# A Swin block kernel on one core: 16 turns of a hardware loop, or all 128 units written out

**Profiler page.** One profiled execution on the slowest core, in us unless ns is written; L12 is line 12 of the kernel. 1 busy time (PEld: TensorE's weight loads), 2 busy tenths in 40 slices (PEclk: granted clock), 3 DMA queues, 4 the chain that ended last, 5 costly groups with the idle time before them and its releaser, 6 DMA issues.

```text
span 4554.3 us, 211911 instructions
## 1 busy us (share of the span) xinstructions
PE 4201.6 (92%) x88985; PEld 3155.2 (69%) x88985; DVE 3761.9 (83%) x8676; ACT 3025.4 (66%) x4390; POOL 2701.0 (59%) x3362
## 2 busy tenths in 40 slices
PE   3999999999999999999999999999999999999998
PEld 0676777777777776776777677676776777677676
DVE  2788888888888888888888888888888888888886
ACT  0676666667667666666667667666766766666665
POOL 0655656656566565665665665665665656566565
PEclk9999999999999999999999999999999999999999
DMA  2010110111010110110101101101101101011011
GB/s 55 13 28 25 28 28 25 27 28 26 26 28 26 26 28 25 28 27 25 28 25 28 28 24 28 28 24 28 28 24 28 27 25 27 26 28 27 25 28 27
DMA packets 50785, 123.17 MB, mean 27 GB/s; under 512 B 19195, under 2 KB 20315, under 8 KB 49451
## 3 DMA queue, kind: packets, MB, share of 16 engines
q1 hardware_dynamic: 45586, 107.88, 9.1%
q10 hardware_dynamic: 4234, 1.22, 0.1%
HBM read 57.36 MB, written 51.69 MB: 24 GB/s over the span
## 4 chain that ended last, share of the span: by engine, by line
PE 77%; issue 10%; DVE 7%; ACT 4%; ACTq 1%; POOL 0%; DMA 0%; DVEq 0%; POOLq 0%
PE GB L920 19%; PE GB L912 12%; PE AT L878 9%; PE GB L823 8%; DVE probs L663 6%; PE GB L833 5%; PE PV L892 5%; PE GB L903 4%; PE AT L855 4%; PE AT L874 3%; PE AT L866 3%; ACT L548 3%; PE GB L816 2%; ACT gT L548 1%; ACTq L492 1%
## 5 line engine op out<-in xcount | busy, mean ns | idle before, releaser
L443 POOL TENSOR_SCALAR xn<-X,moments,rstd 112x128 f32<-112x128 f32 x1813 | 1413.3, 794 | 27.7 <-POOL rstd L436 27.7
L541 ACT ACTIVATE probs<-probs 113x784 f32<-113x784 f32 x1024 | 877.7, 857 | 576.4 <-DVE probs L663 564.2
L663 DVE TENSOR_TENSOR probs<-AT,bias 113x784 f32<-113x784 f32 x1024 | 948.5, 967 | 340.2 <-PE AT L878 335.5
L672 DVE TENSOR_REDUCE mneg<-AT 113x16 bf16<-113x784 f32 x1028 | 945.2, 961 | 210.4 <-PE AT L866 182.5
L428 POOL TENSOR_TENSOR divided<-by_query,inv 128x112 f32<-128x112 f32 x1026 | 367.8, 379 | 1050.2 <-DVE inv L699 1050.2
L920 PE MATMUL GB<-w,gT 128*112 128x128 f32 x7280 | 863.1, 276 | 8.9 <-issue 3.0
L912 PE MATMUL GB<-h2T,w 128*128 128x448 f32 (+1 forms) x2080 | 799.5, 521 | 43.9 <-ACT gT L548 28.6
L920 PEld LDWEIGHTS GB<-w,gT 128*112 128x112 f32 x7280 | 809.9, 177 | 35.4 <-issue 23.7
L436 POOL TENSOR_TENSOR rstd<-vareps,minus_half 112x7 f32<-112x7 f32 x259 | 388.8, 1501 | 744.8 <-DVE vareps L656 731.1
L548 ACT ACTIVATE gT<-GB,bias 128x448 f32<-128x448 f32 (+1 forms) x1040 | 578.3, 586 | 73.2 <-PE GB L912 51.9
L912 PEld LDWEIGHTS GB<-h2T,w 128*128 128x128 f32 x2080 | 373.8, 193 | 326.8 <-ACT gT L548 124.3
(11 more groups left out here) (62 smaller groups left out, 5170.8 us busy)
## 6 DMA issues: line engine op xcount, KB each, us to landing
X<-in_x SPq DMA_DIRECT2D x262, 112.0 KB
out_dram<-X SPq DMA_DIRECT2D x256, 112.0 KB
X<-in_x SPq DMA_DIRECT2D x262, 84.0 KB
out_dram<-X SPq DMA_DIRECT2D x256, 84.0 KB
first_hot<-k_hot SPq DMA_DIRECT2D x2, 1200.5 KB
vb<-k_hot SPq DMA_DIRECT2D x2, 384.5 KB
w<-in_L_conv_fc_w ACTq DMA_DIRECT2D x2, 256.0 KB
bias_scratch<-vb SPq DMA_DIRECT2D x2, 150.1 KB, 2.8
```

What stands on the lines that cost most here:

```text
L443: last = pool.tensor_scalar(dst[:, t, :], src[:, t, :], moments[i][:, t, 0:1], rstd[i][:, t:t + 1], ALU.subtract, ALU.mult)
L541: nc.scalar.activation(tile, tile, ACT.Exp).then_inc(probs_ready, 1)
L663: dve.tensor_tensor(probs[g % 2][0:ROWS_USED, strips, cols].rearrange("p r (w c) -> p r w c", c=PAIR), AT[0:ROWS_USED, strips, cols].rearr ...
L672: dve.tensor_reduce(mneg[g % 2][:, 2 * p:2 * p + 2, 0:2 * GW], AT[0:ROWS_USED, 2 * p:2 * p + 2, 0:SLOT].rearrange("p r (a k) -> p r a k", ...
```

**Starting point.**

- time, median of 3 runs: 4553.94 us
- time of the profiled execution: 4556.24 us
- its span: 4554.3 us
- its mean granted TensorE clock: 0.988
- TensorE matmul busy (88985 matmuls): 4201.6 us, 92%
- TensorE weight load busy: 3155.2 us, 69%
- VectorE busy: 3761.9 us, 83%
- ScalarE busy: 3025.4 us, 66%
- GpSimd busy: 2701.0 us, 59%
- chain that ended last: PE 77%, issue 10%, DVE 7%, ACT 4%
- instructions in the span: 211911

**Computes.**

```python
h = roll(layernorm(x), (-3, -3))                      # per 7x7 window, N = 49 tokens
q, k, v = split(windows(h) @ qkv_w + qkv_b)           # 16 heads of 8
attn = einsum('bhnd,bhmd->bhnm', q * 8 ** -0.5, k) + rel_bias + shift_mask
ow = einsum('bhnm,bhmd->bhnd', softmax(attn), v)
x = x + roll(unwindow(ow @ proj_w + proj_b), (3, 3))
out = x + gelu(layernorm(x) @ fc1_w + fc1_b) @ fc2_w + fc2_b
```

**Modification.** The hardware loop goes on every engine. The program is written out for all 128 units (16 pairs of 8) as one straight line, TURNS is 1, and s is the Python integer 0: every wait has a constant, and every transfer a fixed address. SyncE's loop and its address registers go, and its waits ahead of transfers no longer add to a semaphore of their own behind each. The order of the work on each engine and its operations stay.

```diff
--- before.py
+++ after.py
@@ -42,7 +42,9 @@
 SCALE = HD ** -0.5
 TOK = 2 * IMG
 BUFS = 4
-UNITS = 8
+PER_PAIR = 8
+BODY = 16
+UNITS = BODY * PER_PAIR
 UTOK = TOK * WS
 NWIN = 2 * IMG // WS
 GROUPS, ROWS = 4, 4
@@ -136,10 +138,11 @@
 def swin_program(nc, x, norm1_g, norm1_b, qkv_w, qkv_b, rel_bias_table, proj_w, proj_b, norm2_g, norm2_b,
                  fc1_w, fc1_b, fc2_w, fc2_b, k_perm, k_ident, k_hot, k_mask, k_rows16, k_turn16, k_spread, k_select,
                  k_parts, out):
-    NS = x.shape[0] // 2
+    PAIRS = x.shape[0] // 2
+    TURNS = PAIRS // BODY
     (before, n_before), (inside, n_inside), (after, _) = general_bank_plan()
     UG = UNITS * GROUPS
-    LAST = NS * UG
+    LAST = TURNS * UG
     MOVED = 4 * 16
     STORED = MOVED + 16
 
@@ -242,7 +245,7 @@
                 return before[key]
             if key in after:
                 b, n = after[key]
-                return b, n_before[b] + NS * n_inside[b] + n
+                return b, n_before[b] + TURNS * n_inside[b] + n
             b, n = inside[key]
             return b, s * n_inside[b] + (n_before[b] + n)
 
@@ -311,12 +314,14 @@
         def rows_of(s, j):
 
 
-            base = s * (2 * IMG)
-            return ((base + (WS * j + SHIFT), 0, WS - SHIFT), (base + (WS * j + WS) % IMG, WS - SHIFT, SHIFT))
+            pair, unit = divmod(j, PER_PAIR)
+            base = s * (BODY * 2 * IMG)
+            return ((base + (pair * 2 * IMG + WS * unit + SHIFT), 0, WS - SHIFT),
+                    (base + (pair * 2 * IMG + (WS * unit + WS) % IMG), WS - SHIFT, SHIFT))
 
         def in_range(row, n):
 
-            return row if isinstance(row, int) else row.with_bounds(min_val=0, max_val=NS * 2 * IMG - n)
+            return row if isinstance(row, int) else row.with_bounds(min_val=0, max_val=PAIRS * 2 * IMG - n)
 
         def addresses(sp, s, units):
 
@@ -354,7 +359,7 @@
         def window_kinds(j):
 
 
-            return 2 if j == UNITS - 1 else 0
+            return 2 if j % PER_PAIR == PER_PAIR - 1 else 0
 
         def bias_cols(t, rows, kind, strips, copies):
 
@@ -395,26 +400,17 @@
                         bias_max32[first:first + N, PAIR * r:PAIR * r + PAIR].rearrange("q (e k) -> q e k", e=2),
                         scratch[1].rearrange("(r p e) q k -> p r q e k", p=2, e=2)[b, r]).then_inc(bias_in, 16)
             for j in range(UNITS):
-                wait_apart(sp, *read_count(0, (j, "Pb")))
-                load(sp, rows_of(*divmod(j + 3, UNITS)), j + 3)
+                sp.wait_ge(*read_count(0, (j, "Pb")))
+                load(sp, rows_of(0, (j + 3) % UNITS), j + 3)
                 if j >= 2:
-                    wait_apart(sp, *read_count(0, (j, "Fb")))
+                    sp.wait_ge(*read_count(0, (j, "Fb")))
                     store(sp, rows_of(0, j - 2), j - 2)
-            with sp.Fori(1, NS) as s:
-
-                past, rows = addresses(sp, s - 1, (6, 7)), addresses(sp, s, range(UNITS))
-                ahead = addresses(sp, (s + 1) & (NS - 1), (0, 1, 2))
-                for j in range(UNITS):
-                    wait_apart(sp, *read_count(s, (j, "Pb")))
-                    load(sp, rows[j + 3] if j < UNITS - 3 else ahead[j + 3 - UNITS], j + 3)
-                    wait_apart(sp, *read_count(s, (j, "Fb")))
-                    store(sp, rows[j - 2] if j >= 2 else past[j + 6], j + 2)
             for j in range(2):
                 sp.wait_ge(*read_count(0, ("back", j, "Fb")))
-                store(sp, rows_of(NS - 1, j + 6), j + 2)
+                store(sp, rows_of(TURNS - 1, UNITS - 2 + j), j + 2)
             for j in range(BUFS):
-                sp.wait_ge(y_out[j], STORED + 2 * MOVED * NS)
-                sp.wait_ge(x_in[j], MOVED * (2 * NS + 1 if j < BUFS - 1 else 2 * NS))
+                sp.wait_ge(y_out[j], STORED + 2 * MOVED * PAIRS)
+                sp.wait_ge(x_in[j], MOVED * (2 * PAIRS + 1 if j < BUFS - 1 else 2 * PAIRS))
 
         @block.gpsimd
         def _(pool):
@@ -466,7 +462,7 @@
             inverse_deviation(0, 2)
             normalise(0, X[1], xn1, 2, range(WS))
             add_proj_bias(1, 2)
-            with pool.Fori(0, NS) as s:
+            for s in range(TURNS):
                 for j in range(UNITS):
                     nxt, past = (j + 2) % BUFS, (j - 1) % BUFS
                     n1, n2, group = s * UNITS + (j + 3), s * UNITS + (j + 1), s * UG + 4 * j
@@ -482,9 +478,9 @@
                     divide_heads(group + 3)
                     add_fc2_bias(past, n2)
             divide_heads(LAST)
-            inverse_deviation(1, NS * UNITS + 1)
-            normalise(1, X2[BUFS - 1], xn2, NS * UNITS + 1, range(WS))
-            add_fc2_bias(BUFS - 1, NS * UNITS + 1)
+            inverse_deviation(1, TURNS * UNITS + 1)
+            normalise(1, X2[BUFS - 1], xn2, TURNS * UNITS + 1, range(WS))
+            add_fc2_bias(BUFS - 1, TURNS * UNITS + 1)
 
         @block.scalar
         def _(act):
@@ -560,7 +556,7 @@
             v_out(0, ("front", "Vb"), 1, 0)
             norm1_out(0, ("front", "T1a"), 0)
             norm1_out(0, ("front", "T1b"), 1)
-            with act.Fori(0, NS) as s:
+            for s in range(TURNS):
                 for j in range(UNITS):
                     odd = (j + 1) % 2
                     for g in range(GROUPS):
@@ -735,7 +731,7 @@
             maxima(0, 0)
             shift_rows(0, 0)
             maxima(1, 1)
-            with dve.Fori(0, NS) as s:
+            for s in range(TURNS):
                 u4 = s * UNITS
                 for j in range(UNITS):
                     kinds = window_kinds(j)
@@ -749,11 +745,11 @@
                         turn_heads(group)
                         invert_sums(group)
                         if g == 1:
-                            residual(s, (j,), past, u4 + (j - 1), s * (2 * MOVED) + (STORED + MOVED * ((j - 1) // BUFS)))
+                            residual(s, (j,), past, u4 + (j - 1), s * (UNITS // BUFS * MOVED) + (STORED + MOVED * ((j - 1) // BUFS)))
                         maxima((g + 2) % GROUPS, group + 2)
                         turn_back((g - 1) % GROUPS, group, oT[(j if g else j - 1) % 2])
                         if g == 0:
-                            dve.wait_ge(x_in[nxt], s * (2 * MOVED) + MOVED * (1 + (j + 2) // BUFS))
+                            dve.wait_ge(x_in[nxt], s * (UNITS // BUFS * MOVED) + MOVED * (1 + (j + 2) // BUFS))
                             layernorm_stats(0, X[nxt], u4 + (j + 3))
                         if g == 1:
                             layernorm_stats(1, X2[past], u4 + (j + 1))
@@ -766,12 +762,12 @@
             turn_heads(LAST)
             invert_sums(LAST)
             turn_back(3, LAST, oT[1])
-            residual(0, ("back", 1), 3, NS * UNITS - 1, STORED + MOVED * (2 * NS - 1))
-            layernorm_stats(1, X2[3], NS * UNITS + 1)
-            dve.wait_ge(x2_biased, NS * UNITS + 1)
+            residual(0, ("back", 1), 3, TURNS * UNITS - 1, STORED + MOVED * (2 * PAIRS - 1))
+            layernorm_stats(1, X2[3], TURNS * UNITS + 1)
+            dve.wait_ge(x2_biased, TURNS * UNITS + 1)
             mlp_out(0, ("back", 0), 0, 2)
             mlp_out(0, ("back", 0), 1, 2)
-            dve.wait_ge(x2_biased, NS * UNITS + 2)
+            dve.wait_ge(x2_biased, TURNS * UNITS + 2)
             mlp_out(0, ("back", 1), 0, 3)
             mlp_out(0, ("back", 1), 1, 3)
 
@@ -939,7 +935,7 @@
             turn_windows(0, ("front", "T1"))
             for x in ("Va", "Vb", "T1a", "T1b"):
                 wait_read(pe, 0, ("front", x))
-            with pe.Fori(0, NS) as s:
+            for s in range(TURNS):
                 for j in range(UNITS):
                     for g in range(GROUPS):
                         group = s * UG + (4 * j + g)
@@ -980,14 +976,14 @@
             pe.wait_ge(pv_read, LAST + 1)
             pe.wait_ge(shift_set, LAST + 1)
             weigh_values(UNITS - 1, GROUPS - 1, LAST)
-            wait_all_read(pe, NS - 1, [(UNITS - 1, x) for x in ("Ta", "Tb")])
+            wait_all_read(pe, TURNS - 1, [(UNITS - 1, x) for x in ("Ta", "Tb")])
             fc1(0, ("back", 0), range(4))
-            pe.wait_ge(edge_moved, NS * UNITS + 1)
+            pe.wait_ge(edge_moved, TURNS * UNITS + 1)
             project_heads(0, ("back", 1), 1)
             fc1(0, ("back", 0), range(4, 8))
             fc2(0, ("back", 0), 0)
             fc2(0, ("back", 0), 1)
-            pe.wait_ge(normed[1], NS * UNITS + 1)
+            pe.wait_ge(normed[1], TURNS * UNITS + 1)
             turn_rows(0, ("back", 1))
             wait_read(pe, 0, ("back", 1, "Ta"))
             wait_read(pe, 0, ("back", 1, "Tb"))
```

**Effect.** Change in run time: -3.1%.

| | before | written out |
|---|---|---|
| time, median, runs of the same chip | 4553.18 us | 4410.23 us (4407.51 to 4411.84) |
| ratio, with its 95% interval | | 0.9687 (0.967 to 0.9703) |
| time of the profiled execution, its span | 4556.24, 4554.3 us | 4407.51, 4405.6 us |
| mean granted TensorE clock | 0.988 | 0.999 |
| TensorE matmul busy | 4201.6 us | 4148.5 us |

What follows compares the result with a forecast made beforehand. It took TensorE with its hand-overs to VectorE and ScalarE to bound the kernel: 4554 us less 100 us for 15 edges gives 4454 us, with some 4 us more off the hand-overs; predicted 4450 us, between 4415 and 4475 us.

Steps and rivals of the forecast that it cites:

- TensorE bounds the kernel, so what lies on it counts: Whole span: TensorE with its hand-overs to VectorE and ScalarE bounds; busy 92%, the chain of waits on it for 77%.
- The edges go, 6.7 us each, 100 us in all: At the loop's 15 edges between 16 turns TensorE stands still; written out, 15 x 6.7 = 100 us go.
- I see no register work there on TensorE and count some 4 us in all.: Hand-overs within a unit: constant waits and fixed transfer addresses may take a little off, some 4 us in all.
- Other engines: Outside TensorE: SyncE is off the chain, so its addresses give nothing; no edge term for another engine's loop.
- Code that is never run twice costs nothing more to fetch: Instruction fetch: the loop body seems brought in anew each turn already, 12.34 MB, so the traffic should stay the same.
- The rival of a late fetch in every unit: Written-out code fetched late in each of 128 units, 3.4 us each, 435 us: about 4890 us; slower had chance 0.05.

**Why the time fell further than predicted.**

The main cause of the 143 us is that the loop went, from TensorE above all (written out alone it gave 95 us), and it has two parts. At each of 15 edges the next instructions had to be fetched before anything could run (a packet of them landed 1.86 to 2.53 us into TensorE's branch, which ended only behind that), worth 85 us by the traces: so much longer were the 30 units next to an edge than 30 units inside a turn. And the waits took their values from registers, worth 59 us by the traces: a unit away from an edge took 33.60 us in the mean before and 33.13 us after. The times of other programs bracket both: for the edges 66 us (taken away by a prefetch hint alone, which leaves some stall) to 92 us (by the slope between programs with one and seven edges), for the registers 51 us (what is left when that slope is taken to no edge) to 76 us (what the hinted loop, with its rest of a stall, still lies above the written-out program).

- **TensorE bounds the kernel, so what lies on it counts.** Right. Written out on TensorE alone the kernel took 4450.7 us against 4545.8 us; with every engine but TensorE written out it still took 4532.4 us.
- **The edges go, 6.7 us each, 100 us in all.** Right in kind, and nearly in size: with 64 and with 16 units in a body, the times 4467.7 and 4504.5 us give 6.1 us an edge, 92 us in all, and the traces of before and after 5.7 us, 85 us in all. The 6.7 us had a flaw that hid itself. The distance between two edges was set against eight times 33.35 us, and 33.35 us is the shortest unit in a turn, not the typical one: the median is 33.66 us. Written out, a unit takes 33.07 us, and 273.51 - 8 x 33.07 = 8.95 us a turn is what there was to gain, edge and registers together.
- **"I see no register work there on TensorE and count some 4 us in all." This step failed.** The sum put values from registers at next to nothing. TensorE executed 28 register instructions a unit, which the page does not count as busy and the timeline does not show. With them and one edge left on TensorE, and constants on all other computing engines, the kernel took 4459.2 us; without the edge's 6.1 us that is 43 us above the change, and with registers on the other engines too it is 51 us by the times, 59 us by the units in the traces of before and after. These 51 to 59 us in the place of 4 us are the miss. There was a hint of it to be seen: 111 waits without a releaser ahead of a group's first score matmul, where 15 edges explain only 15. The other 96 are not TensorE's registers alone: with TensorE written out and the other engines in their loops 96 are left, 18.5 us in all, and only with every engine written out do they go, down to 3.
- **Other engines.** Their loops were left out of the sum. They are no large cause alone (13 us), but their edges appear once TensorE's is gone: VectorE then stands 2.52 us at its own first edge and TensorE waits for it. With TensorE alone written out, the units next to those edges are 27.5 us longer in all than the others, and a unit away from them is 0.09 us longer than in the written-out program, 11 us over all units. That is how 95 us and 13 us apart become 143 us together.
- **Code that is never run twice costs nothing more to fetch.** Right. The rival of a late fetch in every unit did not happen: waits without a releaser fell from 10% to 5% of the chain, and the larger instruction queue carried less, 11.65 MB against 12.34 MB: 0.2 MB for TensorE instructions that are gone, and 0.5 MB that was read at the edges on top of the instructions executed.

The edge is a fetch and not a branch. TensorE's closing branch is 3.33 to 4.01 us long in the records when taken and 0.08 us when not. With one hint instruction at the head of each turn on TensorE, VectorE and ScalarE it is 0.45 to 0.48 us, TensorE's idle time ahead of the first matmul (2.03 to 2.70 us at the 15 edges) is gone, and the kernel takes 4485.8 us against 4551.8 us with every branch still there. The packets of the larger instruction queue, 16 KB each, say the same: 753 before, 739 with the hint, 737 with seven edges, 725 with one, 711 written out (13 of the 14 from 725 to 711 are the register instructions that are gone). VectorE and ScalarE, which execute 725 and 445 instructions a turn, needed 2.73 to 3.06 us and 2.48 to 2.92 us from the end of the branch to the next instruction that their sequencer executes, and 0.45 to 0.51 us and 0.16 to 0.17 us with the hint; GpSimd, with 268 instructions a turn and without a hint, needed 0.19 to 0.24 us in both kernels. With seven edges its body has 532 instructions and it needed 2.43 to 2.70 us; with one edge, 2116 instructions and 2.86 us. So a short body was spared here: 268 instructions of GpSimd were, ScalarE's 445 and GpSimd's 532 were not, and no run has a length between. Code written out has no such stall: the longest wait of TensorE without a releaser after the change is 0.9 us (19 ahead of L888, 8.6 us in all).

Each edge also cost clock: the granted clock fell to 0.5 behind each of the 15, for 92 us in all, after idle times like 2.03 us ahead of L874 and 1.37 us ahead of L840 at one of them, and the four L912 matmuls there took 2.81 us instead of 1.77 us. In the hinted loop and in the written-out program no such stretch is left in the middle of the run. This is inside the price of an edge, not beside it; the same matmuls were busy for 4201.6 us before, 4165.7 us with the hint and 4148.5 us written out, so its part can be some 50 us at most, and no run measures it by itself.

The place of the code in a body of 8 units costs nothing that shows. With TensorE in a loop and constants on all other engines, a unit away from an edge takes 33.48 us in the mean with 8 units in the body and 33.47 us with 64.

Where the registers' 0.47 us of a unit lie can be read from the starts of TensorE's matmuls, in means over the units away from an edge, before against after. From L892 of group 0 to the L912 behind it 0.25 us go, ahead of the scores of group 2 0.18 us, ahead of those of group 3 0.09 us, and 0.15 us inside group 2; 0.22 us come back as a longer wait for the GELU. In medians, the wait ahead of the scores of group 3 is 0.37 us with registers on TensorE and 0.28 us without, whatever the other engines have. The one ahead of group 2's is 0.29 us with registers on both sides, 0.19 us with TensorE's or the others' alone and 0.10 us with none. Left open is why 28 register instructions of 32 to 37 ns weigh so much at these places: no run separates the arithmetic from the waits that take its results.

**What to carry to other kernels.**

Price a hardware loop by its edges (5.7 to 6.1 us each here, with the clock's fall) and by its register instructions, and count the latter in the program, as a profile of busy time leaves them out. Where writing out is no choice, a prefetch hint on the closing branch gave 66 us of the 143 us here. Take a period from many units and not from two, and look at the mean of like units beside the median. Expect that the stall of another engine, hidden under the one removed, comes out, as VectorE's 2.52 us did here.

**What the runs showed of the hardware.**

- A taken branch to code some 11,500 instructions back has a record of 3.33 to 4.01 us on TensorE, and 0.45 to 0.48 us with the hint; the same branch not taken 0.08 to 0.09 us.
- The edge stalls TensorE twice: the first matmuls of the body run, and then up to 2.2 us pass ahead of L840 with no releaser, 24.6 us over 15 edges. The hint removes the first stall whole and the second to about a half (13.1 us over 15 edges). TensorE's instruction queue carries two packets of 16 KB more for each edge without the hint (753 against 724 that the executed instructions fill) and about one with it (739), and at each of the 15 edges without it L840 runs 1.16 to 1.56 us after the second of them has landed (5.19 to 6.40 us after the start of the branch), with it 1.38 to 1.74 us after the landing of the first one behind the branch. This speaks for a second late fetch, of the code behind the target; no run takes it away by itself.
- TensorE written out but VectorE and ScalarE looped still has stretches at a granted clock of 0.5 behind their edges (4 of 15, 3.4 us each): a stall handed over can cost clock as well.
